# Feed-forward routing weights: VectorE block transpose and memory instead of TensorE, with the routing one step later

**Trace summary.** The page is one execution under the profiler, slowest core; times in us unless marked ns, Lnnn a source line. Parts: engine busy times, 40 slices in busy tenths (PEclk is TensorE's granted clock), DMA queues, the critical chain, the costliest instruction groups (busy, mean ns, idle before and its releaser), DMA issues.

```text
span 311.1 us, 6500 instructions
## 1 busy us (share of the span) xinstructions
PE 293.2 (94%) x2184; PEld 235.8 (76%) x2184; DVE 235.3 (76%) x722; ACT 149.4 (48%) x306; POOL 168.8 (54%) x252
## 2 busy tenths in 40 slices
PE   7999899999999999998899999999999999999990
PEld 3876566676767767676788888988888888888880
DVE  3599887899998999678675395683966849669675
ACT  3633275655757556567333532535326353253513
POOL 4980064765637556652741754617546166387914
PEclk9999999999999999999999999999999999999997
DMA  6765676032322300002341060320602306025102
GB/s 190 243 206 181 231 281 229 27 104 68 108 62 65 92 18 6 5 2 90 117 134 72 2 204 0 101 106 3 204 0 82 124 1 206 1 58 182 34 0 68
DMA packets 27542, 30.38 MB, mean 98 GB/s; under 512 B 3026, under 2 KB 18998, under 8 KB 27510
## 3 DMA queue, kind: packets, MB, share of 16 engines
q1 hardware_dynamic: 27012, 29.75, 29.9%
q10 hardware_dynamic: 498, 0.23, 0.3%
HBM read 22.27 MB, written 7.50 MB: 96 GB/s over the span
## 4 chain that ended last, share of the span: by engine, by line
PE 69%; DVE 16%; issue 8%; POOL 2%; ACT 2%; DMA 1%; ACTq 0%; POOLq 0%; DVEq 0%
PE banks L1389 25%; PE banks L1436 14%; PE banks L1319 6%; DVE banks L912 4%; PE banks L1348 3%; PE banks L1328 3%; PE banks L1332 3%; PE banks L1317 2%; PE banks L1372 2%; PE banks L1288 1%; PE banks L1274 1%; PE banks L1352 1%; POOL silu_w L635 1%; DVE causal_keys L892 1%; DVE m_neg L912 1%
## 5 line engine op out<-in xcount | busy, mean ns | idle before, releaser
L1389 PE MATMUL banks<-f_hi,up_gate 128*128 128x512 f32 x256 | 96.9, 417 | 0.5 <-ACT silu L801 0.5
L635 POOL TENSOR_TENSOR silu_w<-silu,wb_sb 128x512 f32<-128x512 f32 x48 | 62.5, 1317 | 22.2 <-ACT silu L801 15.7
L801 ACT ACTIVATE silu<-banks,gate_b 128x512 f32<-128x512 f32 x64 | 43.7, 685 | 46.7 <-PE banks L1389 37.1
L1108 DVE SCALAR_TENSOR_TENSOR hid_w<-banks,b_cols,silu_w 128x512 f32<-128x512 f32 x48 | 35.7, 746 | 35.3 <-POOL silu_w L635 30.9
L701 ACT ACTIVATE probs<-banks 128x1024 f32<-128x1024 f32 x64 | 48.4, 809 | 29.0 <-PE banks L1328 29.0
L1389 PEld LDWEIGHTS banks<-f_hi,up_gate 128*128 128x128 f32 x256 | 48.3, 189 | 10.7 <-DVE hid_w L1108 1.8
L912 DVE CUSTOM_DVE_ANT_0 banks<-banks,causal_keys 128x256 f32<-128x256 f32 x128 | 51.0, 450 | 4.0 <-PE banks L1319 3.9
L1436 PEld LDWEIGHTS banks<-down_w,hid_w 128*128 128x128 f32 x384 | 50.2, 191 | 3.9
L1436 PE MATMUL banks<-down_w,hid_w 128*128 128x128 f32 x384 | 50.7, 275 | 0.0
L1389 PE MATMUL banks<-f_lo,up_gate 128*128 128x512 f32 x128 | 50.2, 392 | 0.0
L564 POOL TENSOR_TENSOR step<-step 1x1 f32<-1x1 f32 x64 | 11.8, 185 | 58.1 <-ACT probs L701 57.8
(11 more groups left out here) (185 smaller groups left out, 505.9 us busy)
## 6 DMA issues: line engine op xcount, KB each, us to landing
wb_sb<-w_rows SPq DMA_DIRECT2D x48, 256.0 KB, 4.4
q_st<-qk_rows SPq DMA_DIRECT2D x8, 384.0 KB
k_st<-qk_rows SPq DMA_DIRECT2D x32, 96.0 KB
x_sb<-in_L_attn_x_dram SPq DMA_DIRECT2D x4, 256.0 KB, 3.9
qk_rows<-qk_parts SPq DMA_DIRECT2D x2, 512.0 KB, 3.2
qk_rows<-qk_parts SPq DMA_DIRECT2D x1, 1024.0 KB, 4.7
qk_rows<-xb_sb SPq DMA_DIRECT2D x1, 1024.0 KB, 4.7
qk_rows<-x SPq DMA_DIRECT2D x1, 1024.0 KB, 6.4
```

What stands on the lines that cost most here:

```text
L635: pool.tensor_tensor(silu_w[e % 2][:], silu[e % 2][:], wb_sb[s % 2][:, e, :], ALU.mult).then_inc(silu_w_done, 1)
L801: act.activation(silu[u % 2][:], gate_bank[u % 2], ACT.Silu, bias=gate_b[:, e:e + 1]).then_inc(silu_done, 1)
L1108: dve.scalar_tensor_tensor(out=dst[:], in0=up_bank[u % 2], scalar=up_b, in1=factor[:], op0=ALU.add, op1=ALU.mult).then_inc(hid_done, 1)
L1389: last = pe.matmul(bank, w, f[s % NF][:], start=(k == 0), stop=(k == 2))
```

**Starting point.**

| what | value |
|---|---|
| median of three runs | 313.21 us |
| the profiled execution: its time / its span | 312.79 us / 311.1 us |
| TensorE busy | 293.2 us (94%), granted clock 0.993 |
| VectorE busy | 235.3 us (76%) |
| GpSimd busy | 168.8 us (54%) |
| ScalarE busy | 149.4 us (48%) |
| chain that ended last | TensorE 69%, VectorE 16%, issue 8% |
| `wb_sb` reads, each 256 KB | 48, median 4.4 us from issue to landing (3.1 to 6.8) |
| TensorE busy from 198 to 215 us / 300 to 311 us | 17.00 of 17.00 us / 3.00 of 11.00 us |

**Task.**

```python
for j in range(C):                                   # C = 2 rounds
    residual = xf                                    # [2048, 128]
    gate = xf @ router_W[j] + router_b[j]            # [2048, 6]
    _, ids = jax.lax.top_k(gate + gate_bias[j], 2)
    sel = (ids[:, :, None] == jnp.arange(E)[None, None, :]).any(axis=1)
    weights = softmax(where(sel, gate, -inf))        # [2048, 6]
    h = einsum('nh,ehi->eni', xf, exp_Wup) + exp_bup[:, None, :]
    h = silu(einsum('eni,eij->enj', h, exp_Wg) + exp_bg[:, None, :]) * h
    eo = einsum('eni,eih->enh', h, exp_Wdown) + exp_bdown[:, None, :]
    combined = einsum('ne,enh->nh', weights, eo)
    s = (xf @ share_Wup + share_bup).reshape(-1, 2, 128)
    s = silu(s @ share_Wg + share_bg) * s
    share_out = (s @ share_Wdown + share_bdown).sum(axis=1)
    y = residual + combined + share_out
    xf = y * rsqrt(mean(y * y, -1) + EPS) * norm_w[j]
```

**Modification.** The transposes of `w_tok_s` on TensorE and the two copies on ScalarE are gone, and with them a bank of PSUM. VectorE transposes `w_tok_s`, now padded to 32 columns for each of the 4 token tiles, in blocks of 32 x 32 into `w_rows_s`. Four DMAs write its blocks to DRAM, one reads 18 rows back as `w_t`, and six read the broadcast rows as before. In time, the routing of a step (12 small VectorE operations) moves from units 4 and 5 of two steps before to units 0 and 1 of the step before; the tanh from unit 7 to unit 3 and `weigh` from unit 0 to unit 4; the feed-forward transposes, their copy and the low part go from units 0/1/1 to 1/2/2, the router's gate products from unit 3 to 4, and the RMS scaling from unit 6 to 7.

```diff
...
 FF_EPS = 1e-6
 ROUTER_STEPS = 16
 ROUTER_FIRST = 6
-RAW = 32
+RAW = 3 * E
+WCOLS = 32
 NF = 3
 NHID = 4
 
...
         sel_sum = sb("sel_sum", [P, GT])
         g_diff = sb("g_diff", [P, GT, E])
         g_tanh = sb("g_tanh", [P, GT, E])
-        w_tok_s = sb("w_tok_s", [P, GT, RAW + E], F32R)
+        w_tok_s = sb("w_tok_s", [P, GT, WCOLS], F32R)
+        w_rows_s = [sb(f"w_rows_s{q}", [P, GT, WCOLS]) for q in range(2)]
         w_t = [sb(f"w_t{r}", [P, GW], F32R) for r in range(2)]
         silu = [sb(f"silu{r}", [P, GW]) for r in range(2)]
-        w_raw = [sb(f"w_raw{q}", [RAW + E, GW]) for q in range(2)]
         wb_sb = [sb(f"wb_sb{q}", [P, E, GW]) for q in range(2)]
         hid_s = [sb(f"hid_s{r}", [P, GW]) for r in range(2)]
         y_out = [sb(f"y_out{g}", [P, GT, D]) for g in range(NG)]
...
 
 
         qk_rows = nc.dram_tensor("qk_rows", [6, HD * H, B * S], F32, kind="Internal").ap()
-        w_rows = nc.dram_tensor("w_rows", [2, E, GW], F32, kind="Internal").ap()
+        w_rows = nc.dram_tensor("w_rows", [2, RAW + E, GW], F32, kind="Internal").ap()
         const_rows = nc.dram_tensor("const_rows", [HU, 4, U, S], F32, kind="Internal").ap()
 
         x_loaded = [sem(f"x_loaded{g}") for g in range(NG)]
...
 
                 q = s % 2
                 sp.wait_ge(wraw_copied, s + 1)
-                sp.dma_start(w_rows[q], w_raw[q][RAW:RAW + E, :]).then_inc(w_sent[q], 16)
+                for i in range(P // WCOLS):
+                    sp.dma_start(w_rows[q].rearrange("c (t i r) -> i c t r", t=GT, i=P // WCOLS)[i],
+                                 w_rows_s[q][WCOLS * i:WCOLS * i + RAW + E, :, :]).then_inc(w_sent[q], 16)
+                sp.wait_ge(w_sent[q], 16 * (P // WCOLS) * (s // 2 + 1))
+                if s == 0:
+                    sp.wait_ge(wt_ready, 4)
+                if s >= 2:
+                    wait_from_1(sp, down_done, (E + 1) * (s - 2) + 1)
+                sp.dma_start(w_t[q][0:RAW, :].bitcast(F32), w_rows[q, 0:RAW, :]).then_inc(wt_in[q], 16)
                 if s >= 2:
                     wait_from_1(sp, silu_w_done, E * (s - 1))
-                sp.wait_ge(w_sent[q], 16 * (s // 2 + 1))
                 for e in range(E):
-                    sp.dma_start(wb_sb[q][:, e, :], w_rows[q, e].rearrange("(o t) -> o t", o=1).broadcast_to((P, GW))).then_inc(wb_in[q][e], 16)
+                    sp.dma_start(wb_sb[q][:, e, :], w_rows[q, RAW + e].rearrange("(o t) -> o t", o=1).broadcast_to((P, GW))).then_inc(wb_in[q][e], 16)
 
             out_tiles = out.rearrange("b (u p) d -> p (b u) d", p=P)
 
...
                 act.wait_ge(router_done, ROUTER_STEPS * s + ROUTER_STEPS - 4)
                 act.activation(g_tanh[:], g_diff[:], ACT.Tanh).then_inc(tanh_done, 1)
 
-            def weights_t(s):
-                q = s % 2
-                act.wait_ge(wT_done, s + 1)
-                act.copy(w_t[q][0:3 * E, :], wT_bank[0:3 * E, :]).then_inc(wT_copied, 1)
-                if s >= 2:
-                    act.wait_ge(w_sent[q], 16 * (s // 2))
-                act.copy(w_raw[q][RAW:RAW + E, :], wT_bank[RAW:RAW + E, :]).then_inc(wraw_copied, 1)
-
             def batch(b, p, first, last):
 
                 if not first:
...
                 if last:
                     router_tanh(0)
                 exps(4 * b + 3, 1)
-                if last:
-                    act.wait_ge(wt_ready, 4)
-                    weights_t(0)
                 if not last:
                     copy_m(b + 1)
                 copy_av(b, p, 2)
...
                     silu_of(s, u)
                     if s == 0 and u == 1:
                         copy_onT(B - 1)
-                    if u == 1 and s + 2 < len(steps):
+                    if u == 2 and s + 2 < len(steps):
                         high_part(s + 2)
                     if s == 0 and u == 1:
                         router_tanh(1)
                     if u == 3 and s:
                         mean_square(s - 1)
-                    if u == 4 and s + 1 < len(steps):
-                        weights_t(s + 1)
-                    if u == 7 and s + 2 < len(steps):
-                        router_tanh(s + 2)
+                    if u == 3 and s and s + 1 < len(steps):
+                        router_tanh(s + 1)
             for half in range(2):
                 act.wait_ge(half_sum, half + 1)
                 if half == 0:
...
                 dve.wait_ge(wtok_zero, 1)
 
                 raw = w_tok_s[:, :, RAW:RAW + E].bitcast(F32)
-                wait(dve, wT_done, s)
+                wait(dve, wraw_copied, s)
                 for dst in (raw, w_tok_s[:, :, 0:E], w_tok_s[:, :, 2 * E:3 * E]):
                     dve.scalar_tensor_tensor(out=dst, in0=g_tanh[:], scalar=1.0, in1=half_sel[:], op0=ALU.add, op1=ALU.mult).then_inc(router_done, 1)
                 dve.wait_ge(router_done, ROUTER_STEPS * s + ROUTER_STEPS - 1)
                 dve.tensor_tensor(w_tok_s[:, :, E:2 * E], raw, w_tok_s[:, :, 0:E].bitcast(F32), ALU.subtract).then_inc(router_done, 1)
+                dve.wait_ge(router_done, ROUTER_STEPS * (s + 1))
+                if s >= 2:
+                    dve.wait_ge(w_sent[s % 2], 16 * (P // WCOLS) * (s // 2))
+                dve.transpose(w_rows_s[s % 2][:].rearrange("p t c -> p (t c)"), w_tok_s[:].bitcast(F32).rearrange("p t c -> p (t c)")).then_inc(wraw_copied, 1)
 
             def batch(b, behind, last):
 
...
                 if u == 2:
                     add_residual(s, g, q, rnd)
                 if rnd < C - 1:
-                    if u == 6:
+                    if u == 7:
                         rms_norm(s, g, q)
                 else:
                     if u == 3:
...
                 ahead = s + 2 < len(steps)
                 for u in range(2 if s == 0 else 0, N):
                     unit(s, u)
-                    if u == 0 and s + 1 < len(steps):
+                    if u in (0, 1) and s + 1 < len(steps):
+                        route(s + 1, steps[s + 1][1], (0,) if u == 0 else (1, 2))
+                    if s and u == 4 and s + 1 < len(steps):
                         weigh(s + 1)
-                    if u == (2 if s == 0 else 1) and ahead:
+                    if u == 2 and ahead:
                         low_part(s + 2)
                     if s == 0 and u == 3:
                         layernorm(B - 1)
-                    if u in (4, 5) and ahead:
-                        route(s + 2, steps[s + 2][1], (0,) if u == 4 else (1, 2))
                     if s + 1 == len(steps):
 
                         behind(s - 1, {1: 2, 2: 3, 5: 6}.get(u, 0))
...
                     pe.wait_ge(y_done, s - NG + 1)
                 if s == 0:
                     pe.wait_ge(max_done, NBANK * B)
-                wait(pe, wraw_copied, s - 1)
                 wait_from_1(pe, flo_done, s)
                 for t in range(GT):
                     src = x1[:, g * GT + t, :] if rnd == 0 else y_out[g][:, t, :]
...
                     pe.matmul(rout_bank[:, at:at + 2 * E], token_hi, rout_parts[:, rnd, :], start=True, stop=False, skip_group_check=True)
                     last = pe.matmul(rout_bank[:, at:at + E], token_lo, rout_parts[:, rnd, 0:E], start=False, stop=True, skip_group_check=True)
                 last.then_inc(gates_done, 1)
-
-            def weights_t(s):
-                pe.wait_ge(router_done, ROUTER_STEPS * (s + 1))
-                wait_from_1(pe, flo_done, min(s + 2, len(steps)))
-                for t in range(GT):
-                    last = pe.transpose(wT_bank[:, P * t:P * t + P], w_tok_s[:, t, :].bitcast(F32), ident[:])
-                last.then_inc(wT_done, 1)
 
             def down(s, q, tile, w, first, last_one, tiles=range(GT)):
                 for t in tiles:
...
                     project(b - 1)
                 scores_for_exp(b, 3)
                 if last:
-                    weights_t(0)
                     gates(1)
                 if not last:
                     transpose_m(b + 1)
...
                             down_expert(s - 1, E - 2 + u)
                     elif u == 2:
 
-                        wait_from_1(pe, wT_copied, s + 1)
+                        pe.wait_ge(wt_in[q], 16 * (s // 2 + 1))
                         if s == 1:
 
                             wait_from_1(pe, res1_done, B)
...
                         down(s, q, hid_sum, down_w[:, E, :], False, False).then_inc(down_done, 1)
                     else:
                         down_expert(s, u - 4)
-                    if u == (1 if s == 0 else 0) and s + 2 < len(steps):
+                    if u == 1 and s + 2 < len(steps):
                         transposes(s + 2)
-                    if u == 3:
-                        if s + 1 < len(steps):
-                            weights_t(s + 1)
+                    if u == 4:
                         if s + 2 < len(steps):
                             gates(s + 2)
             end_step = len(steps) - 1
```

(6 more changed lines are left out.)

**Estimate beforehand.** The prediction took TensorE alone to bound the kernel from about 155 us to the last down products. From 313.2 us it took 3.9 for work and waits removed, added 0.5 for lateness: 309.8 us, range 308.0 to 312.6.

**After the run.** The kernel needs nearly the same time, 0.23% less.

The changed kernel took 312.38 us, median of 16 runs (311.75 to 313.12), beside 313.00 us for the kernel before, median of 16 (312.33 to 314.74). The ratio is 0.9977, with a 95% interval of 0.9966 to 0.9988: 0.7 us faster by the ratio, where 3.4 us had been forecast. The time lies near the upper end of the range of 308.0 to 312.6. The profiled execution went from a span of 311.1 us to 309.9 us.

The account below looks back on a forecast made before the run.

Parts of the forecast that it names:

- 0.44 us a step for four transposes: Full feed-forward stretch: TensorE loses four weight transposes each step, 0.44 us; seven steps lie there, 3.1 us, counted one for one.
- charge for lateness: Step 7: broadcast weights arrive about 3.5 us later, near 286 us; slack hides most, so 0.5 us is charged.
- slack of more than one unit (about 2.3 us): Feed-forward steps: moved routing, copies off ScalarE and VectorE's extra transpose lie behind this slack and count nothing.
- The hand-over from attention: Around 140 to 154.76 us: gains of about 0.2 us for the first transpose and 0.6 us for the low part.
- 0.2 for the first transpose: At 140 us: of its 0.8 us about 0.2 counts, as VectorE paces TensorE there and gains a transpose.
- 0.6 for the low part: At 154.76 us: TensorE waited 0.88 us for the low part; gate products come a unit later, so 0.6 counts.
- The way to the other side: Step 7: late weights hold GpSimd, silu and TensorE throughout; 3.5 to 4 us return, about 313.5 us; no separate chance.

**Why the prediction was wrong.**

**TensorE's work was sized rightly.** The forecast took 0.44 us a step for four transposes and called the feed-forward stretch bound by TensorE. The work left (busy time 293.2 to 289.5 us), and with the two losses below both taken away (the low part put behind the residual sum, and step 7 reading weights that lay ready) the kernel took 309.05 us beside 313.14, a gain of 4.1 us where the forecast had 3.9 us before its charge for lateness. That the sums agree so well is in part luck, as the hand-over below shows.

**The step that failed first: that the other engines have "slack of more than one unit (about 2.3 us)", so that TensorE's time comes off one for one.** The forecast counted the routing's new place, the copies off ScalarE and the extra transpose at nothing for this slack, and gave the low part's new place no price in the steps at all. VectorE does stand idle for 2.07 and 2.63 us in front of two hidden tiles of a step, but another tile of the same step was just in time: it ended at 185.41 us, and its reader on TensorE started at about 185.58. With the new way of the weights in the old order of work the kernel took 312.45 us and a step (from the product that adds the down biases to the same product of the next step) stayed at 19.61 us, 19.63 before. The 0.44 us came back as a wait for that tile, at the end of a row of routing operations, two of which took 1.39 and 1.27 us beside GpSimd's products, as long as before the change.

In the new order a step took 19.46 us, 0.17 less than before instead of 0.44, because of another wait. The low part, which VectorE used to make a unit earlier, now stands directly ahead of the residual sum, and routing operations stand ahead of both. The sum starts 3.38 us after the step's bias product instead of 2.07, ScalarE's mean square and then the silu of unit 4 stand behind it in order, and TensorE's product that needs the bank which this silu frees waits. With the low part behind the residual sum and nothing else changed, the kernel took 310.27 us instead of 312.38, and a step 19.14 us.

**The term that was mis-sized: 0.5 us for the late weights of step 7.** The forecast named the mechanism (in step 7 the first unit already needs the broadcast weights, and they now come later) and placed it rightly: 3.5 us of lateness were estimated, GpSimd waited 4.49. But it let slack cover all but 0.5 us of it. TensorE lost 1.03 us from step 6 to step 7 against before, although it had 0.44 us less to do there, and 0.38 us at the end. When step 7 read the weight rows of step 5, which lay ready, the kernel took 310.67 us, 1.7 us less. Part of the lateness is the transport itself: four writes in 128-byte pieces occupied the queue for 3.20 us, where one write took 0.28 us. From the first write to the issue of the first broadcast it took 4.76 us (276.22 to 280.98), against 1.47 before; the forecast had 2.9.

**The hand-over from attention was under-counted.** 0.8 us were expected there: 0.2 for the first transpose and 0.6 for the low part that TensorE had waited for. The step after it became 1.51 us shorter, 0.44 of it the transpose and 1.07 the vanished wait; with the gate products in their old place a wait of 0.87 us stayed and that step took 20.23 us instead of 19.14. The 0.2 us for the first transpose did not come. At 150 us, ahead of that step, nothing was won: the lead of 0.24 us was there at 133 us already, before the change acts, and TensorE's wait for `o_norm` grew from 0.56 to 1.02 us.

**Main cause of the measured outcome.** The change was worth about 4 us and gave 0.7, because two waits took the rest, each shown by taking it away alone: the silu behind the late residual sum in steps 1 to 5 (putting the low part behind the sum gave 2.1 us by the medians, 1.7 by the spans) and the late weights of step 7 (1.7 and 1.5). Without both, the ratio to the kernel before is 0.9858 (0.9816 to 0.9901). The kernels in which step 7 reads the rows of step 5 compute it with the wrong weights: they measure the loss and are not for use. The way to the other side that the forecast named, late weights, was a right one, but it took about half of what was lost. The residual sum's lateness of 1.31 us has two parts, 0.72 us in front of the hidden tile ahead of it, where the routing now stands, and 0.60 us of the low part. With the low part gone from ahead of it the sum was still 0.71 us late and TensorE lost nothing, so it was the low part, on top of the routing, that used up the slack. Whether the sum would also come in time with the low part in place and the routing operations not stretched by GpSimd stays open: all routing moved to unit 0 ended the stretching, but it delayed the second shared tile and GpSimd behind it, and the kernel took 315.12 us.

**What to carry to other kernels.**

An engine that shows no gap does not prove slack in the others: with every piece in a fixed order, a tile can arrive just as it is wanted, and the time taken off the busy engine then turns into a wait. Before counting such a gain, take in each unit the end of the producer and the start of its reader in the trace, for every tile, and not the largest idle time of the producer. In an in-order engine, look also at what stands in front of the wanted operation: here a 0.68 us subtraction of VectorE, put directly ahead of a sum, cost 0.3 us of TensorE in each step by way of ScalarE's mean square, tanh and silu. A stage whose first unit needs a tile that slack covers in all other stages needs its own estimate.

**What the runs showed of the hardware.**

- A routing operation of VectorE on 128 x 24 elements took 0.18 us alone and 1.22 or 1.00 us beside GpSimd's products; those on 128 x 144 elements 0.30 and 1.27 to 1.39. The reductions among them (`rank`, `sel_sum`) and the hidden tiles, which read PSUM, one tile in SBUF and one bias per partition, were never stretched: 0.30, 0.18 and 0.73 to 0.75 us before and after the change. The Trainium skill, page "SBUF — State Buffer", section "Who interferes with whom", states that a VectorE instruction with two inputs in SBUF contends with a GpSimd instruction that reads SBUF, and that `tensor_reduce` on trn2 never does; the trace agrees with both. It also states that `tensor_scalar` can enter a two-port mode in which it contends; `half_sel`, a `tensor_scalar` with one input, went from 0.18 to 0.82 us beside GpSimd, which agrees; the trace does not show the mode.
- A write of 12 KB from 24 partitions, in four pieces of 128 bytes each, held the DMA queue's issue for 0.77 us, while a write of 12 KB as 6 rows of 2 KB held it 0.28 us. For a chain of dependent transfers the number and form of the writes count, not only their bytes: 48 KB in four writes took 3.20 us to issue. No run separates the number of pieces from their size.
